# NNMF convolution block on eight cores: low halves of h moved to GpSimd and DMA, strips cut at 8 and 6 slots

## What was changed

GpSimd makes all eight low halves of an iteration, as `h - high`, and the sync engine's DMA queue shifts them into `h_odd`, with a semaphore for each strip and group. VectorE copies only high halves. The nine steps of a plane are split into six on high halves and three on the low half, and TensorE takes high steps of later groups ahead of low steps of earlier ones. The strips are cut at slot 8 instead of 7, so the h strips have 8 and 6 slots (448 and 336 elements a partition) and the reconstruction strips 8 and 7. The orders of ScalarE, VectorE and GpSimd around these steps change as shown. The scratch tensors and the buffers of the final MLP follow the new cut.

```diff
-H_CUT = (0, SLOTS // 2, SLOTS)
-R_CUT = (0, SLOTS // 2, R_SLOTS)
+CUT = 8
+H_CUT = (0, CUT, SLOTS)
+R_CUT = (0, CUT, R_SLOTS)
...
@@ sync
+            def shift_low(it, s, g):
+                sp.wait_ge(lo_ready, rank(it, s, g) + 1)
+                a, e = H_CUT[s], H_CUT[s + 1]
+                sp.dma_start(h_odd[64:128, g, 1, a:e, :], h_even[0:64, g, 1, a:e, :]).then_inc(lo_shifted[s][g], 16)
+                sp.dma_start(h_odd[0:64, g, 1, a + 1:e + 1, :], h_even[64:128, g, 1, a:e, :])\
+                    .then_inc(lo_shifted[s][g], 16)
             for it in range(N_ITER):
+                if it > 0:
+                    for g in range(GROUPS):
+                        shift_low(it - 1, B, g)
                 for g in range(1, GROUPS):
                     shift_ratio(it, g)
                 if it < 4:
                     load_residual(it)
+                if it < LAST:
+                    for g in range(GROUPS):
+                        shift_low(it, A, g)
...
@@ gpsimd
             for it in range(N_ITER):
-                for s, g in ((A, 0), (A, 1), (A, 2), (B, 0), (A, 3), (B, 1), (B, 2), (B, 3)):
-                    if it > 0 and (s, g) == (A, 2):
-                        low_part(it - 1, B, 2)
-                    if it > 0 and (s, g) == (B, 0):
-                        low_part(it - 1, B, 3)
-                    xseed_step(it, s, g)
-                for s in range(STRIPS):
-                    partial_sums(it, s)
+                if it > 0:
+                    low_part(it - 1, B, 0)
+                    low_part(it - 1, B, 1)
+                xseed_step(it, A, 0)
+                if it > 0:
+                    low_part(it - 1, B, 2)
+                    low_part(it - 1, B, 3)
+                xseed_step(it, A, 1)
+                xseed_step(it, A, 2)
+                xseed_step(it, A, 3)
+                for g in range(GROUPS):
+                    xseed_step(it, B, g)
+                partial_sum(it, A, 1)
+                partial_sum(it, A, 2)
+                if it < LAST:
+                    low_part(it, A, 0)
+                    low_part(it, A, 1)
+                partial_sum(it, B, 1)
+                if it < LAST:
+                    low_part(it, A, 2)
+                    low_part(it, A, 3)
+                partial_sum(it, B, 2)
...
@@ tensor
+            def transposed_high(it, s, g):
+                if it > 0:
+                    pe.wait_ge(hi_both, rank(it - 1, s, g) + 1)
+                transposed_steps(it, s, g, range(0, HIGH_STEPS))
+            def transposed_low(it, s, g):
+                if it > 0:
+                    pe.wait_ge(lo_shifted[s][g], it * SHIFT_DMA)
+                transposed_steps(it, s, g, range(HIGH_STEPS, len(TRANSPOSED_STEPS))).then_inc(recon_done, 1)
...
                 if it > 0:
-                    for g in range(GROUPS):
-                        transposed_conv(it, A, g)
-                        if g == 0:
-                            channel_sum(it - 1, B)
-                    for g in range(GROUPS):
-                        transposed_conv(it, B, g)
+                    transposed_high(it, A, 0)
+                    channel_sum(it - 1, B)
+                    transposed_high(it, A, 1)
+                    transposed_high(it, A, 2)
+                    transposed_low(it, A, 0)
+                    transposed_high(it, A, 3)
+                    transposed_low(it, A, 1)
+                    transposed_low(it, A, 2)
+                    transposed_low(it, A, 3)
+                    transposed_high(it, B, 0)
+                    for g in range(1, GROUPS):
+                        transposed_high(it, B, g)
+                        transposed_low(it, B, g - 1)
+                    transposed_low(it, B, GROUPS - 1)
...
@@ scalar
                     sum_seed(it - 1, B)
-                    recon_seed(it, A, 0)
                     high_part(it - 1, B, 0)
                     high_part(it - 1, B, 1)
+                    recon_seed(it, A, 0)
+                    high_part(it - 1, B, 2)
+                    high_part(it - 1, B, 3)
                     recon_seed(it, A, 1)
-                    high_part(it - 1, B, 2)
                     recon_seed(it, A, 2)
-                    high_part(it - 1, B, 3)
+                    recon_seed(it, A, 3)
...
                 recon_seed(it, B, 0)
-                recon_seed(it, A, 3)
+                ratio_copy(it, A, 0)
                 recon_seed(it, B, 1)
-                ratio_copy(it, A, 0)
                 ratio_copy(it, B, 0)
...
@@ vector
+            def shift_high(it, s, g):
+                dve.wait_ge(hi_ready, rank(it, s, g) + 1)
+                a, e = H_CUT[s], H_CUT[s + 1]
+                dve.tensor_copy(h_odd[64:128, g, 0, a:e, 2:2 + W], h_even[0:64, g, 0, a:e, 2:2 + W])
+                dve.tensor_copy(h_odd[0:64, g, 0, a + 1:e + 1, 2:2 + W], h_even[64:128, g, 0, a:e, 2:2 + W])\
+                    .then_inc(hi_both, 1)
...
                     channel_inverse(it - 1, B)
                     normalise(it - 1, B, 0)
                     normalise(it - 1, B, 1)
-                    shift_high(it - 1, B)
-                    low_part(it - 1, B, 0)
+                    shift_high(it - 1, B, 0)
                     normalise(it - 1, B, 2)
-                    shift_rest(it - 1, B, 0)
-                    low_part(it - 1, B, 1)
-                    shift_rest(it - 1, B, 1)
+                    shift_high(it - 1, B, 1)
                     normalise(it - 1, B, 3)
+                    shift_high(it - 1, B, 2)
+                    shift_high(it - 1, B, 3)
                     newton(it, A, 0)
-                    shift_rest(it - 1, B, 2)
+                    newton(it, A, 1)
                     ratio(it, A, 0)
-                    newton(it, A, 1)
-                    newton(it, B, 0)
-                    shift_rest(it - 1, B, 3)
+                    newton(it, A, 2)
+                    ratio(it, A, 1)
+                    newton(it, A, 3)
...
-                ratio(it, A, 1)
+                newton(it, B, 0)
+                ratio(it, A, 2)
                 ratio(it, B, 0)
                 newton(it, B, 1)
-                newton(it, A, 2)
+                ratio(it, A, 3)
                 ratio(it, B, 1)
-                ratio(it, A, 2)
-                newton(it, A, 3)
                 newton(it, B, 2)
-                ratio(it, A, 3)
+                newton(it, B, 3)
                 ratio(it, B, 2)
-                newton(it, B, 3)
...
                     normalise(it, A, 0)
                     product(it, B, 1)
                     normalise(it, A, 1)
-                    shift_high(it, A)
-                    low_part(it, A, 0)
+                    shift_high(it, A, 0)
+                    normalise(it, A, 2)
+                    shift_high(it, A, 1)
                     product(it, B, 2)
-                    shift_rest(it, A, 0)
-                    normalise(it, A, 2)
                     normalise(it, A, 3)
-                    low_part(it, A, 1)
+                    shift_high(it, A, 2)
                     product(it, B, 3)
                     channel_total(it, B)
-                    shift_rest(it, A, 1)
-                    low_part(it, A, 2)
-                    low_part(it, A, 3)
-                    shift_rest(it, A, 2)
-                    shift_rest(it, A, 3)
+                    shift_high(it, A, 3)
```

More of the change, by code:

```diff
@@ L27 @@
 PLANES = STRIPS * GROUPS
-H_CUT = (0, SLOTS // 2, SLOTS)
-R_CUT = (0, SLOTS // 2, R_SLOTS)
-H_STRIP = SLOTS // 2
-R_STRIP = R_SLOTS - SLOTS // 2
+CUT = 8
+H_CUT = (0, CUT, SLOTS)
+R_CUT = (0, CUT, R_SLOTS)
+H_MOST = max(CUT, SLOTS - CUT)
+R_MOST = max(CUT, R_SLOTS - CUT)
 SEEDS = 4
@@ L38 @@
 HT = HID // 128
-MT = H_STRIP * W
+MT = H_MOST * W
 MLP_TILES = STRIPS * 4
@@ L90, in build_nnmf_block @@
         r_odd = sb("r_odd", [128, GROUPS, SLOTS, WP])
-        seed = sb("seed", [128, STRIPS, SEEDS, R_STRIP, W])
-        xseed = sb("xseed", [128, STRIPS, SEEDS, R_STRIP, W])
+        seed = sb("seed", [128, STRIPS, SEEDS, R_MOST, W])
+        xseed = sb("xseed", [128, STRIPS, SEEDS, R_MOST, W])
         usum = sb("usum", [128, SLOTS, W])
@@ L95, in build_nnmf_block @@
         work = sb("work", [128, R_SLOTS, W])
-        square = sb("square", [128, PLANES, R_STRIP, W])
+        square = sb("square", [128, PLANES, R_MOST, W])
         wt_t = sb("wt_t", [128, 2, GROUPS, 3, 2, Q], f16)
@@ L109, in build_nnmf_block @@
         b2_sb = sb("b2_sb", [C, 1])
-        m_n, m_y = sb("m_n", [C, STRIPS, 4, MT]), sb("m_y", [C, STRIPS, 4, MT])
+        m_n, m_y = sb("m_n", [C, 4, SLOTS * W]), sb("m_y", [C, 4, SLOTS * W])
         m_hid = sb("m_hid", [128, 2, HT, MT])
-        m_out = sb("m_out", [C, MLP_TILES, MT])
+        m_out = sb("m_out", [C, 4, SLOTS * W])
         GUARDS = (EPS * R_SCALE, EPS * H_SCALE, EPS, LN1_EPS, LN2_EPS)
@@ L127, in conv_bank @@
         def conv_bank(s, g):
-            return bank(GROUPS * s + g, H_STRIP)
+            return bank(GROUPS * s + g, h_size(s))
```

(101 more changed lines are left out.)

23 lines of the change are left out of this document (13 added, 10 removed).

## The program it belongs to

```python
def nnmf_conv2d(x, weight, n_iterations=25, padding=1, groups=4):
    w = jnp.abs(weight)
    w = w / (w.sum(axis=(1, 2, 3), keepdims=True) + EPS)
    x = x / (x.sum(axis=1, keepdims=True) + EPS)
    h0 = jnp.full((N, O, H, W), 1.0 / O, dtype=x.dtype)
    def body(i, h):
        recon = conv_transpose2d(h, w, padding, groups)     # 3 x 3, 4 groups of 24 channels
        ratio = x / (recon + EPS)
        h = h * conv2d(ratio, w, padding, groups)
        return h / (h.sum(axis=1, keepdims=True) + EPS)     # sum over all 96 channels
    return lax.fori_loop(0, n_iterations, body, h0)

def block(x, ln1_w, ln1_b, ln2_w, ln2_b, w_nnmf, w1, b1, w2, b2):
    x = x + nnmf_conv2d(jax.nn.relu(layernorm_cf(x, ln1_w, ln1_b)), w_nnmf)
    xl = jnp.transpose(x, (0, 2, 3, 1))
    h = layernorm_last(xl, ln2_w, ln2_b)
    h = jax.nn.gelu(h @ w1 + b1, approximate=False) @ w2 + b2
    return jnp.transpose(xl + h, (0, 3, 1, 2))
```

## Where the time went without the edit

| what | value |
|---|---|
| device time, three executions | 1138.77, 1138.92, 1142.2 us; median 1138.92 us |
| span of the profiled execution, slowest core | 1137.0 us (cores 1132.1 to 1137.5 us) |
| mean granted TensorE clock of the slowest core | 0.932 |
| TensorE matmul busy | 936.7 us (82%) |
| VectorE busy | 921.7 us (81%) |
| ScalarE busy | 555.5 us (49%) |
| GpSimd busy | 389.9 us (34%) |
| chain that ended last | VectorE 58%, TensorE 20%, ScalarE 13%, issue 8%, DMA 1% |

### Profiler output for the unedited kernel

How to read it: one execution, slowest core, us unless ns; L and a number is a source line. 1 busy time by engine, 2 the same in 40 slices (tenths; PEclk the granted TensorE clock), 3 DMA queues, 4 the chain that set the end, 5 groups by cost and what they waited for, 6 DMA issues and landing times.

```text
span 1137.0 us, 16831 instructions; the slowest of 8 cores (1132.1 to 1137.5 us)
## 1 busy us (share of the span) xinstructions
PE 936.7 (82%) x6276; PEld 434.9 (38%) x6276; DVE 921.7 (81%) x1725; ACT 555.5 (49%) x1039; POOL 389.9 (34%) x382
## 2 busy tenths in 40 slices
PE   1797888887888788789789888888888988887977
PEld 0443333333334344344344344344334433343333
DVE  9679779878877977977987887797797798789651
ACT  2555446346445445544634644554554463464452
POOL 7133333234324324324323433432433442343200
PEclk8899998999999999999999989989989989989989
DMA  4010011000000000000000000000000000000142
GB/s 56 1 32 15 19 32 27 7 22 21 1 22 21 1 21 22 11 10 22 22 1 21 22 1 22 21 8 15 21 14 8 22 21 1 22 21 1 49 137 76
DMA packets 32978, 25.18 MB, mean 22 GB/s; under 512 B 19472, under 2 KB 32800, under 8 KB 32896
## 3 DMA queue, kind: packets, MB, share of 16 engines
q1 hardware_dynamic: 27008, 22.50, 8.2%
q10 hardware_dynamic: 5504, 1.20, 0.5%
q0 software_dynamic: 384, 0.40, 0.3%
HBM read 5.20 MB, written 4.42 MB: 8 GB/s over the span
## 4 chain that ended last, share of the span: by engine, by line
DVE 58%; PE 20%; ACT 13%; issue 8%; DMA 1%; POOL 0%; DVEq 0%; ACTq 0%
PE ps L435 14%; DVE h_odd L836 11%; DVE h_odd L835 11%; DVE h_even L848 8%; DVE h L829 8%; DVE h L817 4%; PE ps L400 4%; ACT r_odd L614 4%; ACT seed L548 3%; DVE norm L762 3%; DVE r_even L812 2%; DVE ps L761 2%; ACT r_odd L613 2%; DVE ps L805 2%; ACT seed L551 1%
## 5 line engine op out<-in xcount | busy, mean ns | idle before, releaser
L418 PE MATMUL ps<-h_odd,wt_t 128*64 128x392 f16 (+1 forms) x1800 | 409.1, 381 | 82.5 <-DVE h_odd L836 82.0
L435 PE MATMUL ps<-r_even,wt_c 128*64 128x392 f32 x1200 | 415.3, 495 | 22.1 <-ACT r_odd L614 22.1
L435 PE MATMUL ps<-r_odd,wt_c 128*64 128x392 f32 x1200 | 416.7, 496 | 0.0
L418 PE MATMUL ps<-h_even,wt_t 128*64 128x392 f16 (+1 forms) x1800 | 409.1, 381 | 0.0
L361 POOL TENSOR_TENSOR xseed<-xn,seed 128x392 f32<-128x392 f32 x200 | 217.3, 1093 | 381.3 <-ACT seed L551 371.3
L418 PEld LDWEIGHTS ps<-h_odd,wt_t 128*64 128x64 f16 x1800 | 203.4, 119 | 288.1 <-DVE h_odd L836 148.6
L435 PEld LDWEIGHTS ps<-r_even,wt_c 128*64 128x64 f32 x1200 | 153.2, 135 | 255.7 <-issue 232.7
L625 ACT ACTIVATE h_even<-h 128x392 f16<-128x392 f32 x192 | 99.3, 531 | 269.8 <-DVE h L829 269.8
L418 PEld LDWEIGHTS ps<-h_even,wt_t 128*64 128x64 f16 x1800 | 203.5, 120 | 1.0
L817 DVE TENSOR_TENSOR h<-h,ps 128x392 f32<-128x392 f32 x200 | 111.4, 558 | 109.0 <-PE ps L435 108.9
L435 PEld LDWEIGHTS ps<-r_odd,wt_c 128*64 128x64 f32 x1200 | 153.2, 135 | 0.0
(11 more groups left out here) (77 smaller groups left out, 586.5 us busy)
## 6 DMA issues: line engine op xcount, KB each, us to landing
r_odd<-r_even SPq DMA_DIRECT2D x75, 101.5 KB, 2.1
r_odd<-r_even SPq DMA_DIRECT2D x75, 87.0 KB, 2.1
y_scratch<-h SPq DMA_DIRECT2D x2, 784.0 KB, 8.6
n_scratch<-xn SPq DMA_DIRECT2D x2, 784.0 KB, 5.4
x_res<-in_x_dram SPq DMA_DIRECT2D x16, 73.5 KB
m_n<-n_scratch SPq DMA_DIRECT2D x8, 147.0 KB
m_y<-y_scratch SPq DMA_DIRECT2D x8, 147.0 KB
out_dram<-m_out ACTq DMA_DIRECT2D x8, 147.0 KB, 3.0
```

What stands on the lines that cost most here:

```text
L418: last = pe.matmul(dst[tile:tile + 64], wt_t[:, w_part, g, kx, :, :] .rearrange("p a b -> p (a b)"), src[:, g, h_part, a:e, col:col + W], ...
L435: last = pe.matmul(dst[tile:tile + 64], wt_c[:, g, kx, :, :].rearrange("p a b -> p (a b)"), src[:, g, a:e, kx:kx + W], start=kx == 0, stop ...
```

## Measured

Run time went up by 4.5%.

The changed kernel takes 1189.71 us (median; 1187.05 to 1197.49) against 1140.26 us for the kernel before, measured beside it (1138.77 to 1142.2). The ratio is 1.0446, interval 1.041 to 1.0482: slower by 4.5%.

The account below looks back on a forecast made before the run. VectorE was taken to bound the loop except while the convolution runs. The first stretch's 2.9 us less and the second's 1.6 us more gave net -1.3 us over 24 iterations, about -30 us: 1110 us, range 1076 to 1142.

Parts of the forecast that it names:

- six low halves an iteration: VectorE's share of the chain: the change removes these low halves, 0.68 us each, 4.1 us of VectorE an iteration.
- The copies: VectorE's high-half copies, the doubtful term: about half of sixteen delayed by GpSimd, 9 to 10 us an iteration against 10.2 before.
- The last high half of B: First stretch: it comes about 9 us after the channel sum of B instead of 12.5.
- Between the last normalise of A and the total of B: Second stretch: 0.6 + 1.0 + 1.0 us, with GpSimd's second partial sum of B behind the last low half.
- The transfers of the low halves: Transfers of GpSimd's low halves: several microseconds of slack.
- The uneven cut: Second stretch: strip A's eight slots add 0.7 us.
- total of B to the third convolution of A: First stretch, from the channel sum of B until three quarters of the convolutions are left: 24.5 to 21.6 us, 2.9 less.
- from there to the next total of B: Second stretch, from three quarters of the convolutions left to B's next total: 16.8 to 18.4 us, 1.6 more.
- without a gap, as before: First stretch, after the last high half of B: ScalarE works gapless through seven seeds and its copies, 12 us.
- The strongest way to the other side: Every copy meets GpSimd, waits about 0.6 us more; both stretches lose 1 us again, about 1150 us; slower given 0.19.

## Review

### Why the prediction was wrong

The forecast was 1110 us, 30 us faster; the measured time is 1189.71 us against 1140.26 us, 4.5% slower.

**What held.** VectorE was to lose its six low halves an iteration, 4.1 us: the low halves' 95.5 us are gone from it, 4.0 us over 24 iterations. The copies came out cheaper than the 9 to 10 us an iteration that were expected, at 8.1 us (83.5 + 110.3 us over 24). The last high half of B was to come about 9 us after the sum of B; in the cycle read it came 9.3 us after. Between the last normalise of A and the total of B, 2.6 us were expected, for a high half, a low half and a partial sum in GpSimd's queue; 2.55 us were measured. The transfers of the low halves were to have slack: TensorE's waits for them come to 0.3 us in all. The uneven cut was priced at 0.7 us an iteration after the first convolutions, and from the third convolution of A to the total of A the loop took 0.6 us more.

The forecast cut an iteration at the third convolution of strip A. In its terms (means over the middle 22 cycles, us):

| stretch | before | forecast | measured |
|---|---|---|---|
| total of B to the third convolution of A | 24.14 | 2.9 less | 23.59, 0.55 less |
| from there to the next total of B | 16.83 | 1.6 more | 19.76, 2.93 more |

So both steps failed, by 2.35 and by 1.33 us. The second is where the time over the kernel before comes from; the first is why nothing made up for it.

**The step that failed between the two channel totals: VectorE's normalises were kept at their old length.** The forecast priced collisions with GpSimd for the copies alone. The stage from the total of A to the total of B grew from 11.38 to 13.67 us, 2.29 us, and 24 times that is 55 us, about the whole loss of the loop. Normalises read two tensors in SBUF and write SBUF, and one of 128x448 that started during a GpSimd operation took 1.21 or 1.10 us instead of 0.63; copies took 0.94 us instead of 0.27; a ratio step that reads PSUM and started during a GpSimd operation kept its 0.62 us. The four normalises of the stage grew by 1.38 us in sum, 1.06 of it by these collisions and the rest by their width. The copies grew by 0.51 us, because six instead of four now stand ahead of the total; two of them had been held up before the change too. A wait of 1.42 us for GpSimd's partial sum came in, and 1.13 us of low halves went off VectorE. With GpSimd's low halves cut to one slot (the rest of them left out) the stage fell to 11.17 us, the mean normalise from 0.778 to 0.581 us, and the kernel to 1083.78 us, in one execution. With the partial sum put ahead of the last low half the wait vanished, two copies became 1.27 us longer in all, and the time stayed at 1187.2 us. So the main cause of the slowdown is the low halves on GpSimd beside VectorE's work in SBUF: they hold up normalises and copies, and they push back the partial sum. Taking away the queue's wait alone wins nothing, as the collisions take its place.

The Trainium skill, GPSIMD Engine Reference, section Specifications, says that GpSimd shares its SBUF interfaces with VectorE and contends with VectorE instructions in a two-port mode or with two SBUF inputs. By that rule the normalise, with its two SBUF inputs, collides with GpSimd, and so does the float16 copy if it runs in such a mode; the ratio step, with one input in PSUM, does not. The trace agrees, with 1.21 against 0.63 us for the normalise, 0.94 against 0.27 us for the copy, and 0.62 us for the ratio step beside GpSimd.

**The step that failed ahead of the convolutions: 2.9 us to be won from the sum of B to the third convolution.** Only 0.55 us were. The step assumed that TensorE runs at full clock and that ScalarE works "without a gap, as before" for 12 us behind the last high half of B. That premise misread the kernel before, whose 12 us hold a gap of 1.58 us. In the changed kernel the same way took 14.3 us in the cycle read, with gaps of 0.52 and 1.11 us on ScalarE and slow convolutions on TensorE. TensorE idled 5.08 us ahead of the sum of B and 2.72 us ahead of the first convolution, and after both the granted clock was 0.50 and 0.56, so the sum took 1.49 us instead of 0.83, and convolution matmuls came 0.75 us apart instead of 0.375. The slow sum stands in all 24 cycles, the slow convolution in 17. With idle matmuls filling both gaps the clock was 0.99, the stretch 22.55 us and the kernel took 1165.88 us. The new place of the Newton step of B3 ahead of the ratio of B2 made VectorE wait for ScalarE's last seed and delayed the ratio copy that releases the third convolution. Put back beside the filling it brought the stretch to 21.5 us, and the kernel to 1139.85 us; put back alone, with the clock still falling, the kernel took 1182.53 us. The 21.6 us of the forecast were there, hidden by the clock and by this order. That the two numbers meet so closely is partly luck, as the forecast had counted on a ScalarE without gaps.

The Trainium skill, TensorE: Matmul & The Clock Gate, section Why this matters for your kernels, warns that idle gaps between bursts of matmuls send the clock back to its lower level; the granted clock of 0.50 behind the 5.08 us idle agrees.

**The strongest way to the other side** was put as every copy waiting about 0.6 us more and each of the two stretches losing 1 us, 1150 us; 2 us an iteration over 24 iterations on top of 1110 us would be 1158 us. Its direction was right, its instruction was not: copies became cheaper in sum, normalises dearer by 45 us (153.2 against 108.5 us busy), and the clock was not in it.

What stays open is how the 106 us between full and one-slot low halves divide. In the stage between the totals 1.81 of 2.50 us are normalises and copies that became shorter, and 0.69 us a shorter wait. In the other stage VectorE's normalises and copies lost 2.5 us and the stage 1.9 us, and how much of that is collision and how much clock was not separated. No kernel was run with the new order and the low halves back on VectorE.

### What to carry to other kernels

Before moving an elementwise operation from VectorE to GpSimd, list what VectorE runs beside it: in this trace normalises with two SBUF inputs and float16 copies were held up by GpSimd, steps that read PSUM were not, and a forecast must stretch all of the former, not only the copies already seen to wait. A new order can also leave TensorE longer idles (5.08 us instead of 2.00 ahead of the sum of B), so look at the granted clock behind each of them, in more than one cycle. Where two small causes stand one behind the other, undoing one alone may win little (7 us here for the order, 24 us for the clock) and both together much more (50 us).

### What the runs showed of the hardware

That a float32 normalise with two SBUF inputs nearly doubles when it starts during a GpSimd operation (0.63 to 1.21 us, 128x448) was not expected. Of two operations that met, it was the one that started second that became longer: the normalise that began 0.36 us before a low half took 0.62 us, and one that began 0.20 us after a partial sum took 1.21 us. The whole trace of the changed kernel bears this out: all 150 copies that started during a GpSimd operation took 0.71 to 1.20 us, against 0.24 to 0.28 us for the others, and the 78 normalises that did took 0.97 to 1.21 us, against 0.51 to 0.63 us for nearly all others. The 136 Newton, ratio and product steps with an input in PSUM that started during one kept their 0.56 to 0.63 us. In the cycle shown the held copies ended 0.1 to 0.2 us and the held normalises 0.48 us after GpSimd's operation.

Nor was it expected that 2.72 us of idle ahead of the convolutions went with a clock of 0.56 in the stretch behind it, while 2.00 us ahead of the sum of B in the kernel before went with a clock of 1.00. The length of the idle alone does not decide it: with the order alone put back, one idle of 1.81 us stood ahead of a slow first convolution (3.9 us), and those of 2.06 to 2.08 us ahead of fast ones (2.3 us).
